# Three full expert tiles computed between routing stages, and a loop of 36 tiles instead of 39

**Trace summary.** How to read it: one execution, slowest core, us unless ns; L and a number is a source line. 1 busy time by engine, 2 the same in 40 slices (tenths; PEclk the granted TensorE clock), 3 DMA queues, 4 the chain that set the end, 5 groups by cost and what they waited for, 6 DMA issues and landing times.

```text
span 597.0 us, 17830 instructions
## 1 busy us (share of the span) xinstructions
PE 528.8 (89%) x5674; PEld 451.5 (76%) x5675; DVE 332.8 (56%) x982; ACT 290.0 (49%) x704; POOL 167.7 (28%) x305
## 2 busy tenths in 40 slices
PE   6889889999999998660299999999999999999991
PEld 4557657786867776550289999999999999999980
DVE  5555685877777879756034444444444444444430
ACT  3477667587785865521034333443444444434330
POOL 3111230325232313577202222222222222222221
PEclk9899999999999999955599999999999999999997
DMA  6999991000001053469502222222222222222211
GB/s 203 339 333 333 333 365 46 3 2 1 3 3 38 2 179 127 135 230 373 211 25 36 35 36 35 35 37 37 41 35 37 42 35 35 35 35 35 35 19 18
DMA packets 49040, 58.83 MB, mean 99 GB/s; under 512 B 3030, under 2 KB 45535, under 8 KB 48866
## 3 DMA queue, kind: packets, MB, share of 16 engines
q1 hardware_dynamic: 40856, 48.22, 25.4%
q0 software_dynamic: 7152, 9.38, 9.7%
q10 hardware_dynamic: 986, 0.60, 0.4%
HBM read 28.60 MB, written 29.58 MB: 97 GB/s over the span
## 4 chain that ended last, share of the span: by engine, by line
PE 83%; DVE 5%; issue 3%; POOL 3%; DMA 2%; ACT 1%; SPq 0%; ACTq 0%; DVEq 0%; POOLq 0%
PE ps_s L979 24%; PE ring L989 22%; PE ring L838 5%; PE ring L869 5%; PE ring L898 5%; PE ring L883 4%; PE ring L823 3%; PE ring L916 2%; PE ring L906 2%; PE ps_s L860 2%; PE ring L927 2%; POOL routed_rows L610 2%; PE ring L965 1%; PE ring L816 1%; PE ring L940 1%
## 5 line engine op out<-in xcount | busy, mean ns | idle before, releaser
L979 PEld LDWEIGHTS ps_s<-oT,x 128*128 128x128 f32 x1248 | 147.4, 194 | 4.1 <-ACT probsT L766 1.3
L979 PE MATMUL ps_s<-oT,x 128*128 128x128 f32 x1248 | 147.9, 277 | 1.6 <-ACT oT L755 1.6
L989 PE MATMUL ring<-experts,probsT 128*128 x624 | 141.2, 379 | 0.8 <-DVE gates L1270 0.8
L635 POOL DMA_INDIRECT out_x<-onorm,slot_tok x39 | 65.9, 1688 | 234.5 <-DVE onorm L1272 234.5
L989 PEld LDWEIGHTS ring<-experts,probsT 128*128 128x128 f32 x624 | 115.5, 190 | 15.3 <-issue 1.2
L766 ACT ACTIVATE probsT<-ps_s,cols 128x128 f32<-128x128 f32 x312 | 101.8, 368 | 42.9 <-PE ring L989 30.7
L1251 DVE COPY x<-experts 128x512 f32 x156 | 64.6, 455 | 46.6 <-PE ps_s L979 45.5
L755 ACT ACTIVATE oT<-ring 128x256 f32<-128x256 f32 x39 | 15.0, 384 | 147.0 <-PE ring L965 147.0
L589 POOL TENSOR_SCALAR veps<-mv 128x1 f32<-128x1 f32 (+1 forms) x52 | 11.8, 227 | 159.2 <-DVE mv L1056 157.1
L704 ACT ACTIVATE probsT<-ring 128x512 f32<-128x512 f32 x64 | 34.8, 594 | 25.2 <-PE ring L869 25.0
L1085 DVE TENSOR_REDUCE smax<-ps_s 128x16 f32<-128x1024 f32 x32 | 38.4, 1201 | 13.2 <-PE ps_s L860 13.1
(11 more groups left out here) (149 smaller groups left out, 647.4 us busy)
## 6 DMA issues: line engine op xcount, KB each, us to landing
routed_rows<-empty SPq DMA_DIRECT2D x1, 17550.0 KB, 66.2
experts<-in_w SPq DMA_DIRECT2D x16, 1024.0 KB, 11.8
xn<-routed_rows SPq DMA_DIRECT2D x39, 130.0 KB, 2.1
x<-in_x SPq DMA_DIRECT2D x4, 512.0 KB, 7.8
out_x<-x SPq DMA_DIRECT2D x4, 512.0 KB, 3.2
experts<-in_mats SPq DMA_DIRECT2D x3, 512.0 KB, 6.5
b_rows<-in_vecs SPq DMA_DIRECT2D x1, 1024.0 KB, 10.0
experts<-in_mats SPq DMA_DIRECT2D x1, 768.0 KB, 5.5
```

The costliest lines, as they stand in the source:

```text
L635: pool.indirect_dma_start(out=out, out_offset=bass.IndirectOffsetOnAxis(ap=slot_tok[:, 0:1], axis=0), in_=ysb[:, :], in_offset=None, compu ...
L979: mm = pe.matmul(hidden_chunk(k), w1s[:, c, k * P:(k + 1) * P], xgT[:, c, :], start=(c == 0), stop=(c == C - 1))
L989: pe.matmul(ps_y[:, 0:D], hidT[:, k, :], experts[:, bass.ds(e * EW + (C * FF + k * D), D)], start=(k == 0), stop=(k == KF - 1)).then_inc(y ...
```

**Starting point.**

| what | us |
|---|---|
| median of 3 runs | 597.21 (596.97 to 597.93) |
| the profiled execution, its own time | 598.83 |
| span of that profile | 597.0 |
| TensorE matmul, busy | 528.8 (89%) |
| VectorE, busy | 332.8 (56%) |
| ScalarE, busy | 290.0 (49%) |
| GpSimd, busy | 167.7 (28%) |
| share of the chain that ended last: TensorE | 83% |

**Reference program.**

```python
x = x + xcond0(layernorm(x), ctx, tau, delta)
x = x + ffn0(layernorm(x), W_r, W_k, W_v, mu_r, mu_k)
x = x + xcond1(layernorm(x), ctx, tau, delta)
x = x + moe(layernorm(x))

def moe(xf):                                   # xf: 2048 x 256
    probs = softmax(xf @ Wr + br)              # 2048 x 8
    topw, topi = top_k(probs, 2); topw = softmax(topw)
    h = gelu(einsum('td,edf->etf', xf, W1) + b1)      # W1: 8 x 256 x 1024
    eo = einsum('etf,efd->etd', h, W2) + b2           # W2: 8 x 1024 x 256
    return einsum('etd,te->td', eo, comb)      # comb holds topw at topi, else 0
```

**Modification.**

`FIRST_ROUTED` names the first two batches of layer 1. When both are counted, a table stage picks the expert with the most full tiles of their rows (two tiles are taken of it) and a third tile, of the same expert if it has three, else of the next. These three tiles are read back once both batches are scattered, computed by static stages in the list (`fore_rows`, `fore_hidden`, `fore_result`, `fore_weigh`, `fore_add`), and left out of the loop's tables. The loop has 36 slots. The weights of the two experts for them are loaded into the parts for experts 6 and 7, whose own weights ScalarE's queue loads after the loop's first slot; experts 4 and 5 are loaded from that queue ahead of the loop. The loop's tables and its first weight copy become stages of the list. The 20 matmuls that TensorE ran ahead of the loop on waiting are gone. Several lent tensors have other places in SBUF, and every stage has a new place in the list.

```diff
+OF_FIRST = 2
+FORE = OF_FIRST + 1
+SLOTS = TILES - FORE
...
-ROUTE = {0: (122, 125, 118, 123, 129, 140, 142, 144, 145, 163, 154, 159, 154, 159, 156, 155, 151),
-         1: (97, 109, 109, 113, 114, 116, 117, 120, 123, 146, 144, 139, 146, 135, 140, 134, 149),
-         2: (156, 163, 157, 165, 172, 172, 172, 172, 172, 172, 172, 172, 172, 172, 172, 172, 172),
-         3: (139, 149, 146, 146, 150, 152, 153, 161, 163, 170, 163, 163, 170, 170, 170, 170, 168)}
+ROUTE = {0: (83, 84, 85, 88, 88, 88, 89, 96, 105, 124, 108, 108, 106, 106, 127, 118, 118),
+         1: (105, 109, 113, 117, 121, 125, 126, 129, 138, 163, 160, 158, 156, 156, 158, 149, 166),
+         2: (152, 167, 166, 169, 171, 174, 174, 174, 180, 189, 196, 185, 196, 189, 190, 189, 195),
+         3: (162, 167, 161, 166, 168, 168, 168, 168, 168, 195, 174, 171, 178, 168, 179, 175, 178)}
+FORE_TABLES = 166
+TABLES = 182
+FIRST_MATRIX = 189
+FORE_PLACES = {0: (172, 183, 189, 183, 191, 193, 196),
+               1: (185, 193, 189, 190, 196, 196, 196),
+               2: (190, 196, 193, 191, 196, 196, 196)}
...
+            load_fore(0, 0)
+            for b in FIRST_ROUTED:
+                sp.wait_ge(scattered[b], 16 * 2 * JT)
+            for i in range(FORE):
+                row = sp.value_load(fore_row[0:1, i:i + 1], min_val=0, max_val=ROWS - P)
+                sp.dma_start(fore_rows[i], routed[bass.ds(row, P), :]).then_inc(fore_loaded[i], 16)
+            load_fore(0, 1)
+            load_fore(1, 0)
+            load_fore(1, 1)
...
+            def fore_add(i):
+                pool.wait_ge(fore_ready, i + 1)
...
+                pool.indirect_dma_start(out=out, out_offset=bass.IndirectOffsetOnAxis(ap=fore_tok[:, i:i + 1], axis=0),
+                                        in_=fore_y[i], in_offset=None, compute_op=ALU.add).then_inc(fore_added[i], 16)
...
+            act.wait_ge(ring_done, max(RING[s] for s in RING if s[0] == "logits") + 1)
+            act.wait_ge(packed_done, B)
+            for e in range(EARLY + 2, FORE_ROOM):
+                load_expert(act, e)
             act.activation(warm[:, 1:2], warm[:, 0:1], ACT.Gelu)
...
             gelu(0, first=True)
+            act.wait_ge(ring_done, max(RING["fore_result", i] for i in range(FORE)) + 1)
+            for e in range(FORE_ROOM, X):
+                load_expert(act, e)
             xgT_out(2)
...
+            def fore_hidden(i, h):
+                read_of(pe, "fore_rows", i)
+                pe.wait_ge(fore_weights[fore_room(i)], 32)
+                bank = ringed("fore_hidden", i, h)
+                for m in range(KF // 2):
+                    at = (h * KF // 2 + m) * P
+                    for c in range(C):
+                        mm = pe.matmul(bank[:, m * P:(m + 1) * P], fore_first(i)[:, c, at:at + P], fore_xT[:, c, :],
+                                       start=(c == 0), stop=(c == C - 1))
+                mm.then_inc(ring_done, 1)
+
+            def fore_result(i):
+                for h in range(2):
+                    read_of(pe, "fore_hidden", i, h)
+                bank = ringed("fore_result", i)
+                for k in range(KF):
+                    mm = pe.matmul(bank[:, 0:D], fore_hidT[i % len(fore_hidT)][:, k, :], fore_second(i)[:, k, :],
+                                   start=(k == 0), stop=(k == KF - 1))
+                mm.then_inc(ring_done, 1)
...
-            pe.wait_ge(packed_done, B)
-            pe.wait_ge(scattered[BLOCKS[-1][1]], 16 * 2 * JT)
-            keep_going(20, ring[RING["ranks", BLOCKS[-1][1]] % BANKS])
...
+            def fore_tables_(*_):
+                link(dve.tensor_tensor(ft[:, 0, :], count[:, :], region[:, :], ALU.subtract))
...
+                dve.tensor_copy(fore_expert[:, :], fore_exp[0:1, :]).then_inc(fore_tables, 1)
...
+                dve.tensor_copy(fore_row[:, :], fore_at[0:1, :, 0]).then_inc(fore_tables, 1)
```

More of the change, by code:

```diff
@@ L45 @@
 REGION = B * L
[L46 to L47 removed]
+TILES = (2 * B * L - X) // P + X
+SPARE = TILES - 2 * B * L // P
+OF_FIRST = 2
+FORE = OF_FIRST + 1
+SLOTS = TILES - FORE
 ROWS = X * REGION + SPARE * P
@@ L78 @@
 LAST = len(BLOCKS) * JT - 1
+FIRST_ROUTED = [b for l, b in BLOCKS if l == 1][:2]
 def block_of(n):
@@ L162, in order_of_stages @@
                 put(at[9 + 2 * j + k], ("scatter", b, j, k))
+    put(FORE_TABLES, ("fore_tables",))
+    put(TABLES, ("tables",))
+    put(FIRST_MATRIX, ("first_matrix",))
+    for i, at in FORE_PLACES.items():
+        put(at[0], ("fore_rows", i))
+        put(at[1], ("fore_weights", i))
+        for h in range(2):
+            put(at[2 + h], ("fore_hidden", i, h))
+        put(at[4], ("fore_result", i))
+        put(at[5], ("fore_weigh", i))
+        put(at[6], ("fore_add", i))
     b = BLOCKS[0][1]
@@ L206 @@
 for s, n in RING.items():
-    if s[0] == "value":
-        assert ORDER.index(("gated",) + s[1:]) < min(ORDER.index(x) for x in RING if RING[x] >= n + BANKS)
+    read_in = {"value": "gated", "fore_result": "fore_weigh"}.get(s[0])
+    if read_in:
+        assert ORDER.index((read_in,) + s[1:]) < min([ORDER.index(x) for x in RING if RING[x] >= n + BANKS], default=len(ORDER))
+assert all((ORDER.index(("places", b)) < ORDER.index(("fore_tables",))) == (b in FIRST_ROUTED) for b in range(B))
 CHOICE = {(part, b): sum(("choose", x, part) in NTH and NTH["choose", x, part] < NTH["choose", b, part] for x in range(B))
@@ L268, in lent @@
             return a
-        mats = lent(MATS * C, D)
+        qT = lent(B, C, L)
+        kbd = lent(2 * B * C, QH * S)
+        mats_late = lent((MATS - FV) * C, D)
+        room[0] = (EARLY + 2) * EW
+        xnT = lent(B, C, L + 1)
+        shifted = lent(H * S)
+        r8 = lent(B, 11, JT, X)
+        FORE_ROOM = X - 2
+        room[0] = FORE_ROOM * EW
+        mats = lent(FV * C, D)
         assert FV * C * D == EW
         mixed_r = lent(B, C, L)
-        qT = lent(B, C, L)
-        xnT = lent(B, C, L + 1)
-        kbd = lent(2 * B * C, QH * S)
-        shifted = lent(H * S)
-        r8 = lent(B, 11, JT, X)
         def mat(m, c):
-            return mats[:, m * C + c, :]
+            return mats[:, m * C + c, :] if m < FV else mats_late[:, (m - FV) * C + c, :]
         vbd = sb("vbd", [P, 2 * B * PAIRS, VW])
@@ L334, in hidden_chunk, with fore_room, fore_first, fore_second @@
             return ps_s[:, q * 512 + at:q * 512 + at + P]
-        xg = xn[:, 0, :]
+        early_b, next_b = (b * JT for b in FIRST_ROUTED)
+        fore_rows = [xn[:, early_b + i, :] for i in range(FORE)]
+        fore_xT = xn[:, early_b + FORE, 0:D].rearrange("p (c t) -> p c t", c=C)
+        fore_y = [xn[:, next_b + i, 0:D] for i in range(FORE)]
+        fore_hidT = [x[:, t:t + JT, :].rearrange("p t d -> p (t d)").rearrange("p (k t) -> p k t", k=KF)
+                     for t in (early_b, next_b)]
+        assert FORE < JT and early_b < 2 * JT and next_b < 2 * JT and JT * D == KF * P
+        fore_sum = gates[:, 1, :]
+        fore_w = sb("fore_w", [P, FORE, 3])
+        fore_tok = sb("fore_tok", [P, FORE], U32)
+        fore_exp = sb("fore_exp", [P, 2])
+        fore_expert = sb("fore_expert", [1, 2], I32)
+        fore_row = sb("fore_row", [1, FORE], I32)
+        fore_at = sb("fore_at", [P, 3, 2])
+        used = sb("used", [P, X + 1])
+        step_up = sb("step_up", [P, X])
+        ft = sb("ft", [P, 7, X])
+        f1 = sb("f1", [P, 6])
+        def fore_room(i):
+            return 0 if i < OF_FIRST else 1
+        def fore_first(i):
+            at = (FORE_ROOM + fore_room(i)) * EW
+            return experts[:, at:at + C * FF].rearrange("p (c f) -> p c f", c=C)
+        def fore_second(i):
+            at = (FORE_ROOM + fore_room(i)) * EW + C * FF
+            return experts[:, at:at + KF * D].rearrange("p (k d) -> p k d", k=KF)
+        xg = xn[:, next_b + FORE, :]
         xgT = oT[:, 0, :, :]
         hidT = probsT
-        w1s = x[:, 0:C * FF // D, :].rearrange("p t d -> p (t d)").rearrange("p (c f) -> p c f", c=C)
+        w1s = x[:, NT - C * FF // D:NT, :].rearrange("p t d -> p (t d)").rearrange("p (c f) -> p c f", c=C)
         ysb = onorm
@@ L406, in build @@
         scattered = [sem(f"scattered{b}") for b in range(B)]
-        xout = sem("xout")
+        xout_first = sem("xout_first")
+        xout_last = sem("xout_last")
+        fore_tables = sem("fore_tables")
+        fore_weights = [sem(f"fore_weights{k}") for k in range(2)]
+        fore_loaded = [sem(f"fore_loaded{i}") for i in range(FORE)]
+        fore_ready = sem("fore_ready")
+        fore_added = [sem(f"fore_added{i}") for i in range(FORE)]
         tab_step = sem("tab_step")
@@ L469, in load_mats @@
                 part = slice(MATS_LOADED[k] * C, MATS_LOADED[k + 1] * C)
-                sp.dma_start(mats[:, part, :], src[:, part, :]).then_inc(ld_mats[k], 16)
+                to = mats[:, part, :] if MATS_LOADED[k] < FV else mats_late[:, part.start - FV * C:part.stop - FV * C, :]
+                sp.dma_start(to, src[:, part, :]).then_inc(ld_mats[k], 16)
             def load_x(b):
```

(165 more changed lines are left out.)

47 lines of the change are left out of this document (17 added, 30 removed), and 6 rows, old and new, of the table FEED.

**Effect.** New time over old: 0.9665, so faster.

| | before | after |
|---|---|---|
| median, us | 597.09 (596.26 to 597.93, 4 runs) | 578.7 (577.26 to 637.51, 4 runs) |
| ratio to before, 95% interval | | 0.9665 (0.9614 to 0.9715) |
| timed a second time, beside experiments | 596.04 (13 runs) | 578.1, ratio 0.9702 (0.966 to 0.9744) |
| span of the profile, us | 597.0 | 576.1 |

The change makes the kernel faster by 18 to 20 us.

What follows compares the result with a forecast made beforehand. The prediction took the loop to be bound by TensorE, with TensorE hardly working ahead of it. From 597.2 us it took 21.3 for three slots and 2 for the remaining terms together: 574 us, range 565 to 586.

Steps and rivals of the forecast that it cites:

- three slots leave the loop: In the TensorE-bound loop: three slots fewer at 7.09 us each, 21.3 us gained on the path that sets the end.
- the tiles would find room in TensorE's idle stretch: Ahead of the loop, 260 to 290 us: TensorE, busy 6.8 of 30 us, takes three tiles' products, some 24 to 30 us.
- together as a gain of 2 us: Ahead of the loop and at its start: fast clock, shorter GpSimd tail, new tables and weight loads, netting 2 us gained.
- The new order frees time by itself: Ahead of the loop: one batch's scatters move into attention, 10 us, against table operations of about 6 us and weight loads.
- GpSimd's tail: GpSimd's scatters ahead of the loop: one batch's move into attention takes out 8 × 1.26 = 10 us.
- new table work: Ahead of the last two batches' choice: some 29 dependent VectorE operations at 0.2 us, costing about 6 us.
- The early tiles end where the loop's rows are ready: Ahead of the loop: three tiles begin at about 263 us and end near 290, where the loop's rows are ready before the change.
- ScalarE's weight loads: ScalarE issues weight loads ahead of the loop and after its first slot, costing 1 to 4 us.
- The loop starts at a fast clock: Loop start: following the early tiles at once, its first product runs at a fast clock, saving up to 2 us.
- The rival of the forecast: Ahead of the loop: stretched attention and half-clock early tiles (39 us) delay its start over 21 us, about 602 us; slower 0.07.

**Why the prediction was right, and where it was off.**

**The main cause: three slots leave the loop.** The forecast was 3 × 7.09 = 21.3 us of gain from them. With only the three slots put back into the loop, and the three tiles still computed ahead of it, the kernel took 599.7 us in place of 577.2 and 577.9: the slots are worth 21.8 to 22.5 us. The loop is bound by TensorE, its period is 7.2 us in both kernels, and each slot less is a period less. That term, and the forecast that the tiles would find room in TensorE's idle stretch, were right: TensorE's busy time between 260 and 290 us rose from 6.8 to 22.7 us.

**The step that was mis-sized: all that happens ahead of the loop and in its first slots, "together as a gain of 2 us".** Measured, that sum is a loss: with the three slots back, the kernel is 3.5 us slower than before the change (599.7 against 596.2 us), where a gain of 2 should have made it faster. The total of 574 us was 3 to 5 us too low, within its range of 565 to 586. The parts:

- *The new order frees time by itself*: forecast as up to 10 us of GpSimd's tail less 6 of new table work, less what ScalarE's loads cost. With the new order alone, without early tiles and with 39 slots, the kernel took 592.6 and 592.5 us in two timings, 3.5 and 3.6 us less than before. In that run the loop's first product started 11.3 us earlier by the profile, but the second only 8.5 us earlier (295.7 against 304.2), since ScalarE's loads fell between them. Which part of the order brings the gain (earlier scatters, tables moved into the list, no waiting matmuls) was not told apart.
- *The early tiles end where the loop's rows are ready*, so that they cost nothing: forecast as a start at 263 and an end near 290 us. They ran from 266.95 to 292.2 us, 25.2 us as forecast (24 to 30). But the new order also brought the rows forward: slot 0's had landed at 280.7 us, so the tiles, not the rows, set the loop's start: its first product came at 293.1 us, against 285.7 with the new order alone. The gain of earlier scatters and the free room for the tiles could not both be had in full. Adding the early tiles, with their tables, row loads and weight loads, to the new order, with the loop still at 39 slots, raised the time from 592.6 to 599.7 us: they cost 7.1 us. Much of it is one wait: the second weight matrix of the first tile is issued behind the wait for the scatters. Issued ahead of it, the kernel took 573.5 us, 3.7 to 4.4 us less than the changed kernel.
- *ScalarE's weight loads, 1 to 4 us*: with these eight loads left out (the loop then used another expert's weights) the kernel took 569.8 us, 7.4 to 8.1 us less, about twice the top of the forecast. Their issues hold ScalarE, for whose copy of slot 1's rows TensorE waits: it starts 0.06 us after the last issue ends. They also fill the DMA engines while SyncE loads those rows, but this wait lies inside the other. TensorE stood idle for 5.2 us in all.
- *The loop starts at a fast clock, up to 2 us*: this came true at slot 0, whose product took 3.85 us in place of 5.95, and was lost at slot 1, whose product took 5.77 us in place of 3.83. After the two waits the granted clock was 0.51 between 300 and 305 us, the lower of the two levels (1.2 GHz).

These prices overlap. Taken as steps from one timed kernel to the next, the new order with ScalarE's loads in it is −3.5, the early tiles +7.1 and the three slots −22.5 us, together −19.0; that they add up to the whole follows from taking them so and proves nothing further. The 4 us of the one matrix are part of the early tiles' 7.1. ScalarE's loads stand in the kernel with the new order alone too, and what that kernel would take without them was not run. The rival of the forecast, early tiles at half clock that push the loop back by over 21 us, did not come about: only their first 16 matmuls ran at a granted clock of 0.50 and the next 16 at 0.70; from 274.3 us on it was 1.00.

How far the full DMA engines lengthen ScalarE's issues, beside delaying the rows, was not told apart: the run without the loads takes both away. With the new order alone, where the DMA engines were half busy meanwhile, the four issues ahead of that copy took 3.0 us in place of 5.0. That the slot 1 delay would vanish if the loads were only moved was not tried.

**What to carry to other kernels.**

Work moved out of a loop bound by one engine pays a full period per turn, if that engine is idle somewhere else; what it costs is read where the moved work ends, so look for the last input of its first piece (here one weight matrix queued behind an unrelated wait). Compare the first few turns of the loop in both traces, not only its start: a head start can be gone by the third turn. A large load issued from an engine that also computes can cost in two ways, by the time in which its issues hold that engine and by delaying small loads that share the DMA engines with it; read from the trace which of the two ends last (here the held engine), for mending the other alone gains nothing.

**What the runs showed of the hardware.**

- Issuing a 1 MB load took ScalarE 0.37 and 0.49 us for the first two of a group, but 2.43 and 1.59 us for the next two, with other loads still under way; no activation of ScalarE ran during the last two. With the new order alone, where the DMA engines were half busy meanwhile, the same four took 0.37, 0.49, 0.60 and 1.40 us.
- A load of 130 KB of rows took 2.1 us from issue to landing (median over the whole run), and 5.2 us (median of two) between 285 and 305 us, while loads of 1 MB moved about 360 GB/s.
- TensorE stood idle for 3.2 and then 2.1 us, with 0.7 us of work between, and its next 32 matmuls took 5.77 us in place of 3.84; the granted clock of that stretch was 0.51. With the new order alone, one idle stretch of 3.67 us at the same place was followed by 32 matmuls in 3.83 us at a granted clock of 1.00, and in the repeat of that run one of 3.40 us by 32 in 6.44 us at 0.56: there the length of the idle stretch alone did not tell which level followed.
